# Expert weights in two tables, loaded in two phases, and all gate multiplications on ScalarE

**Profile.** The page is one execution under the profiler, slowest core; times in us unless marked ns, Lnnn a source line. Parts: engine busy times, 40 slices in busy tenths (PEclk is TensorE's granted clock), DMA queues, the critical chain, the costliest instruction groups (busy, mean ns, idle before and its releaser), DMA issues.

```text
span 588.3 us, 13080 instructions
## 1 busy us (share of the span) xinstructions
PE 462.7 (79%) x3793; PEld 445.8 (76%) x3793; DVE 433.6 (74%) x1819; ACT 326.3 (55%) x902; POOL 361.0 (61%) x354
## 2 busy tenths in 40 slices
PE   2769989999998978987619878999998889888000
PEld 2668989899998978887619878999998888777000
DVE  4575785989898897778356586544569899889774
ACT  3132435353635427744227446776789888878432
POOL 2465554364645567777773077777777777277770
PEclk9787989999999999897959889999999999999555
DMA  7898786878788793525945245656766877676541
GB/s 199 256 318 261 268 280 217 259 277 263 261 272 284 226 337 113 204 84 164 332 141 174 80 120 157 181 173 181 213 165 165 225 214 222 166 207 171 165 120 45
DMA packets 127572, 120.04 MB, mean 204 GB/s; under 512 B 8432, under 2 KB 111120, under 8 KB 127376
## 3 DMA queue, kind: packets, MB, share of 16 engines
q1 hardware_dynamic: 117568, 101.73, 55.3%
q0 software_dynamic: 8192, 16.79, 10.1%
q10 hardware_dynamic: 1744, 0.69, 0.5%
HBM read 69.37 MB, written 41.94 MB: 189 GB/s over the span
## 4 chain that ended last, share of the span: by engine, by line
PE 30%; DVE 26%; issue 12%; DMA 12%; ACT 9%; POOL 7%; SPq 3%; DVEq 1%; POOLq 0%; ACTq 0%
PE AG L712 9%; DMA adj_st<-in_adj 7%; POOL gath L479 7%; PE AG L537 7%; PE AG L731 6%; DVE vv L1104 4%; DVE st L1047 3%; DMA pack<-in_L_ffn_b 2%; PE TR L697 2%; DVE sm L1095 2%; PE GP L731 2%; ACT hid L971 2%; SPq L356 2%; ACT xn L794 2%; PE TR L731 2%
## 5 line engine op out<-in xcount | busy, mean ns | idle before, releaser
L469 POOL DMA_INDIRECT expert_inputs<-xhat,pos x128 | 125.7, 982 | 62.3 <-issue 38.6
L479 POOL DMA_INDIRECT gath<-expert_outputs,pos x128 | 127.2, 993 | 49.2 <-issue 48.5
L712 PE MATMUL AG<-pack,hid 128*128 x768 | 122.0, 282 | 9.7 <-DVE ysb L1393 4.9
L712 PEld LDWEIGHTS AG<-pack,hid 128*128 128x128 f32 x768 | 102.2, 194 | 14.5 <-issue 14.0
L537 PE MATMUL AG<-zp,mask_even 128*128 128x258 f32 (+1 forms) x512 | 80.6, 302 | 11.9 <-DVE vv L1104 8.2
L971 ACT ACTIVATE hid<-AG,wc 128x128 f32<-128x128 f32 x224 | 70.3, 369 | 34.9 <-PE AG L731 34.8
L731 PE MATMUL AG<-xsT,wc 128*128 128x128 f32 x448 | 72.1, 286 | 19.0 <-ACT hid L971 9.6
L537 PE MATMUL AG<-zp,mask_odd 128*128 128x258 f32 (+1 forms) x512 | 81.3, 304 | 6.1 <-DVE vv L1104 3.9
L1393 DVE TENSOR_TENSOR ysb<-AG,pack 128x128 f32<-128x128 f32 x192 | 54.9, 286 | 41.6 <-PE AG L712 40.7
L537 PEld LDWEIGHTS AG<-zp,mask_even 128*128 128x128 f32 x512 | 68.7, 199 | 14.2 <-issue 12.8
L731 PEld LDWEIGHTS AG<-xsT,wc 128*128 128x128 f32 x448 | 61.4, 199 | 21.2 <-issue 12.5
(11 more groups left out here) (153 smaller groups left out, 937.8 us busy)
## 6 DMA issues: line engine op xcount, KB each, us to landing
adj_st<-in_adj SPq DMA_DIRECT2D x32, 1024.0 KB, 7.0
expert_inputs<-zero SPq DMA_DIRECT2D x48, 256.0 KB, 7.8
xs<-expert_inputs SPq DMA_DIRECT2D x48, 256.0 KB
expert_outputs<-ysb SPq DMA_DIRECT2D x48, 256.0 KB, 2.5
xhat<-in_x SPq DMA_DIRECT2D x8, 512.0 KB, 8.3
residual<-x1b SPq DMA_DIRECT2D x8, 512.0 KB, 4.5
xhat<-xn SPq DMA_DIRECT2D x8, 512.0 KB, 3.4
out<-h SPq DMA_DIRECT2D x16, 256.0 KB, 3.7
```

The costliest lines, as they stand in the source:

```text
L469: pool.indirect_dma_start(xs_d[g][:, :], bass.IndirectOffsetOnAxis(ap=pos[:, b, k, t:t + 1], axis=0), xhat2[:, b * T + t, :], None).then_i ...
L479: pool.indirect_dma_start(gath[c % 4][:, t * KSEL + k, :], None, y_d[g][:, :], bass.IndirectOffsetOnAxis(ap=pos[:, n // T, k, n % T:n % T ...
L712: m = nc.tensor.matmul(YB[r % 2][:, 0:H], hid[:, r % 4, half, :], pack[:, bass.ds(e, 1), W2C + half * H:W2C + (half + 1) * H] .rearrange(" ...
```

**Starting point.**

| what | value |
|---|---|
| median of 3 runs | 589.09 us (588.92 to 591.35) |
| the profiled execution's own time | 590.07 us |
| its span | 588.3 us |
| PE / PEld busy | 462.7 / 445.8 us (79% / 76%) |
| DVE busy | 433.6 us (74%) |
| ACT busy | 326.3 us (55%) |
| POOL busy | 361.0 us (61%) |
| DMA moved | 120.04 MB, mean 204 GB/s |

**Computes.**

```python
x = x + gnn(layernorm(x), adj)        # x: (8, 1024, 128) float32, adj: (8, 1024, 1024) int32
x = x + ffn(layernorm(x))

# gnn: two convolutions, each  x @ w_root + b + sum over r of (mask_r^T @ x) / deg_r @ w_rel[r],
#      then elu; mask_0 is empty and mask_1 is adj == 1, since both graphs are the same adj
# ffn, for each of the 8192 tokens, 16 experts, 2 of them chosen:
topk_vals, topk_idx = top_k(x @ gate_w + gate_b, 2)
topk_w = softmax(topk_vals)
h = relu(einsum('bsh,ehf->bsef', x, w1) + b1)          # w1: (16, 128, 256)
expert_out = einsum('bsef,efh->bseh', h, w2) + b2      # w2: (16, 256, 128)
sel = take_along_axis(expert_out, topk_idx)
y = x + sum(topk_w * sel)
return layernorm(y) * gamma + beta
```

**Patch.** The tile pack becomes two, w1b1 (first weights and their bias, in the place of adj_st and a little below it) and w2b2 (second weights and b2, in the place of the even mask). The load of w1 is issued in step 7 once the masks are built; those of w2 after the last read of the even mask, and the one of b2 after the first two loads of slots. Each has its own semaphore. ScalarE's copy of b1 into the table and the other waits follow. place_tiles of step 8 moves behind the step's layernorm scalars on VectorE, and a layernorm rsqrt on ScalarE moves behind the first slot evacuation. ScalarE multiplies all eight rows of a quad by their gates, where it did four; VectorE adds by one plain addition where it did four multiply-adds.

```diff
+            graph_phase.enter_context(nc.sbuf_tensor("below_adj_st", [P, E * WCOLS - 2 * T * PW], f32))
+            adj_st = graph_phase.enter_context(nc.sbuf_tensor("adj_st", [P, 2, T, PW], i32))
             mask = [graph_phase.enter_context(nc.sbuf_tensor("mask_even", [P, T, T, P], f32r)), None]
-            adj_st = graph_phase.enter_context(nc.sbuf_tensor("adj_st", [P, 2, T, PW], i32))
-        pack = sb("pack", [P, E, PACK])
+        w1b1 = sb("w1b1", [P, E, WCOLS])
+        w2b2 = sb("w2b2", [P, E, FH * H + H])
...
             keep_x1(NB - 3)
+            sp.wait_ge(dve_mask, NB * PAIRS)
+            sp.wait_ge(act_mask, PAIRS)
+            sp.dma_start(w1b1[:, :, 0:F], w1_d.rearrange("e h f -> h e f")).then_inc(w1_in, 16)
             keep(NB - 3)
             sp.wait_ge(pe_ag, pair_no(1, NB - 1, PAIRS))
-            sp.wait_ge(dve_mask, NB * PAIRS)
-            sp.wait_ge(act_mask, PAIRS)
+            w2_v = w2_d.rearrange("e (c p) h -> c p e h", p=P)
+            sp.dma_start(w2b2[:, :, 0:H], w2_v[0]).then_inc(w2_in, 16)
             keep_x1(NB - 2)
-            sp.dma_start(pack[:, :, 0:F], w1_d.rearrange("e h f -> h e f")).then_inc(pack_in, 16)
-            w2_v = w2_d.rearrange("e (c p) h -> c p e h", p=P)
-            for c in range(FH):
-                sp.dma_start(pack[:, :, W2C + c * H:W2C + (c + 1) * H], w2_v[c]).then_inc(pack_in, 16)
-            sp.dma_start(pack[:, :, B2C:B2C + H], b2_d.partition_broadcast(P)).then_inc(pack_in, 16)
+            sp.dma_start(w2b2[:, :, H:2 * H], w2_v[1]).then_inc(w2_in, 16)
...
             for q in range(2):
                 xs_load(q, 0, q % 2)
+            sp.dma_start(w2b2[:, :, B2C:B2C + H], b2_d.partition_broadcast(P)).then_inc(b2_in, 16)
...
+                    if s == LAG:
+                        pe.wait_ge(w2_in, 16 * FH)
...
+                    if s == 1:
+                        pe.wait_ge(act_yT, NB * 2 - 2)
...
             pe.wait_ge(dve_zlo, NB * 4)
-            pe.wait_ge(act_yT, NB * 2 - 2)
             slot_transposes(0, 0)
             pe.wait_ge(dve_v, 2 * NB * PAIRS)
-            pe.wait_ge(pack_in, 16 * (2 + FH))
...
                     if p == 2 and not conv1:
-                        act.wait_ge(pack_in, 16 * (2 + FH))
-                        nc.scalar.activation(pack[:, :, B1C:B1C + FH], b1c[:], ACT.Copy).then_inc(act_pack, 1)
+                        act.wait_ge(dve_mask, NB * PAIRS)
+                        act.wait_ge(act_mask, PAIRS)
+                        nc.scalar.activation(w1b1[:, :, B1C:B1C + FH], b1c[:], ACT.Copy).then_inc(act_b1c, 1)
...
-            ln_rsqrt(NB + 3, kinds(NB))
...
                 for n in rows:
                     t, k = c * QT + n // KSEL, n % KSEL
-                    if k == 0:
-                        continue
                     m = nc.scalar.activation(gath[c % 4][:, n, :], gath[c % 4][:, n, :], ACT.Copy,
                                              scale=gates[:, t, k:k + 1])
...
-            GATED = {0: (0, 1), 1: (2, 3), 2: (4, 5), 4: (6, 7)}
+            GATED = {0: (0,), 1: (1,), 2: (2, 3), 3: (4, 5), 4: (6, 7)}
...
             slot_evac(0, 0)
+            ln_rsqrt(NB + 3, kinds(NB))
...
-                dve.wait_ge(act_pack, 1)
+                dve.wait_ge(act_b1c, 1)
+                dve.wait_ge(w1_in, 16)
...
-                if placing is not None:
+                if placing is not None and conv1:
                     place_tiles(placing)
...
             ln_rstd(NB + 3, kinds(NB))
+            place_tiles(PLACED[NB])
...
-                for t in range(QT):
-                    n = c * QT + t
-                    link(V.scalar_tensor_tensor(y[:, t, :], y2[:, t, 0, :], gates[:, n, 0:1], xhat2[:, n, :],
-                                                ALU.mult, ALU.add))
+                link(V.tensor_tensor(y, xhat2[:, c * QT:(c + 1) * QT, :], y2[:, :, 0, :], ALU.add))
                 me.wait()
                 V.tensor_tensor(y, y, y2[:, :, 1, :], ALU.add).then_inc(dve_gath, 1)
```

More of the change, by code:

```diff
@@ L42, in gnn_moe_kernel @@
     CT = O0[NG] - C0
-    B1C, W2C, B2C = F, F + FH, F + FH + FH * H
+    B1C, B2C = F, FH * H
     WCOLS = F + FH
-    PACK = F + FH * H + FH + H
     PW = N // PAIRS
@@ L180, in gnn_moe_kernel @@
         conv_w_in, w_in = sem("conv_w_in"), sem("w_in")
-        pack_in = sem("pack_in")
+        w1_in, w2_in, b2_in = sem("w1_in"), sem("w2_in"), sem("b2_in")
         x_in = sem("x_in")
@@ L194, in gnn_moe_kernel @@
         pe_b1, pe_bias = sem("pe_b1"), sem("pe_bias")
-        act_b1, act_pack = sem("act_b1"), sem("act_pack")
+        act_b1, act_b1c = sem("act_b1"), sem("act_b1c")
         pe_xT, pe_hT, pe_yT = sem("pe_xT"), sem("pe_hT"), sem("pe_yT")
@@ L712, in down @@
                     m = nc.tensor.matmul(YB[r % 2][:, 0:H], hid[:, r % 4, half, :],
-                                         pack[:, bass.ds(e, 1), W2C + half * H:W2C + (half + 1) * H]
+                                         w2b2[:, bass.ds(e, 1), half * H:(half + 1) * H]
                                          .rearrange("p o c -> p (o c)"),
@@ L1248, in copy_weights @@
                 wait(dve, act_h, s - (OCT - 1))
-                V.tensor_copy(wc[:, r % OCT, :], pack[:, bass.ds(e, 1), 0:WCOLS].rearrange("p o c -> p (o c)"))\
+                V.tensor_copy(wc[:, r % OCT, :], w1b1[:, bass.ds(e, 1), :].rearrange("p o c -> p (o c)"))\
                     .then_inc(dve_wc, 1)
@@ L1392, in result @@
                 dve.wait_ge(pe_y, s + 1)
+                if s == 0:
+                    dve.wait_ge(b2_in, 16)
                 V.tensor_tensor(ysb[:, u, r % QT, :], YB[r % 2][:, 0:H],
-                                pack[:, bass.ds(e, 1), B2C:B2C + H].rearrange("p o c -> p (o c)"),
+                                w2b2[:, bass.ds(e, 1), B2C:B2C + H].rearrange("p o c -> p (o c)"),
                                 ALU.add).then_inc(dve_y, 1)
```

**Effect.** Run time went down by 1.2%.

| | kernel before | changed kernel |
|---|---|---|
| median | 590.64 us (588.92 to 591.81, 5 runs) | 582.99 us (579.99 to 585.33, 5 runs) |
| ratio to before | 1 | 0.9877, 95% interval 0.9831 to 0.9923 |
| span of the profiled execution | 588.3 us | 578.2 us |
| VectorE / ScalarE busy | 433.6 / 326.3 us | 425.6 / 341.4 us |

What follows compares the result with a forecast made beforehand. It held that two stages matter: the expert phase's start, where every engine stands behind one load, and the combine octets, with ScalarE nearly full. Sum: 589.1 - 12.5 + 4 + 0.8 = 581.4 us; predicted 581, 576 to 587 in 8 of 10.

Steps and rivals of the forecast that it cites:

- The main cause, as forecast: Start of expert phase: all engines stand behind ScalarE's copy of b1, waiting 9.04 us for the last weight load; change removes it.
- 12 to 13 us at the start: Expert phase and its routing start 12 to 13 us earlier; the third group's scatter and gathers can follow by the whole amount.
- some 3 us of tile placing: Start of expert phase: about 3 us of tile placing leaves the way ahead of the layernorm scalars that feed the routing.
- about 0.5 us more in each combine octet, 4 us by octet 19: Combine octets: ScalarE's further gated rows slow each from about 9.8 to 10.2 to 10.3 us; eight count, some 4 us.
- the step that set ScalarE's waits for transposes on top of its busy time: Combine octets: ScalarE's work rises from 8.5 to about 9.7 us; with its waits for transposes, 10.2 to 10.3 us an octet.
- The term that was right: Last quad: ScalarE's four further rows cost 1.28 us, VectorE's 1.15 us shrink to about 0.7; tail grows by 0.8 us.

**Why the prediction was right in time and wrong in two of its steps.**

The time was right: 581 us were forecast, 8.1 us under the 589.1 us known then, and 7.65 us between the medians were measured (582.99 after 590.64). That it was so close is luck: two terms were mis-sized by nearly the same amount, in opposite directions. Too much by some 5 us was counted as gained at the start, and some 4 us were counted as lost in the combine octets where none were.

**The main cause, as forecast.** ScalarE's small copy of b1 into the weight table waited for the last of four weight loads, and VectorE and TensorE stood behind ScalarE. Split waits took that away: the copy came 24.4 us after step 8's projections began before and 15.2 us after, and all that followed moved with it. With the gate multiplications put back, the kernel still had a ratio of 0.9882, so the gain owes nothing to them. With all loads issued as late as before and the rest of the change kept, the third group's scatter came 58.1 us after the projections (57.6 in the changed kernel, 65.0 before), and with the tile placing put back ahead of the scalars it came at 57.0 us, so it is the split of the waits that frees the routing. In the rounds the kernel with the late loads was 0.6% faster than before, not 1.2%, and what the early issue adds is not settled.

**The step that failed: 12 to 13 us at the start.** That term was put together from the 9.04 us wait at the copy of b1 and some 3 us of tile placing ahead of the scalars that feed the routing. It measured 7.4 us at the third group's scatter. The 9.04 us hid 1.8 us that ScalarE spends waiting for VectorE in any case, which leaves 7.3 us (in the kernel before, the exponential behind the copy ran at 296.17 us, and VectorE's input for it was ready at 288.87 us). And the tile placing was moved behind the scalars but not behind the routing, both on VectorE: with it put back ahead, the scalars came 2.8 us later and the scatter 0.6 us earlier. A move in one engine's queue was counted as a removal. TensorE's first matmul did come 13.1 us earlier, but the early octets wait for the routing, and when the fifth octet had begun the lead was 6.9 us.

**The step that failed: about 0.5 us more in each combine octet, 4 us by octet 19.** Eight octets took 77.14 us before, and 75.87 and 76.47 us in two traces after. The prediction took an octet at 9.8 us and expected 10.2 to 10.3; it took 9.6 us before and 9.5 us after. Four more rows on ScalarE did raise its busy share as computed, from 87% to 97%. But the step that set ScalarE's waits for transposes on top of its busy time treated its idle time as fixed. Most of it was slack: its waits for the transposes fell from 5.0 us in eight octets to 1.8. With the gating changed alone in the kernel before, the octets took 76.02 us; with VectorE's four multiply-adds left in place and ScalarE's four further rows added all the same, they took 77.55 us, 1.3 us more than with neither changed in the otherwise changed kernel (76.24 us). So 7 us more work on ScalarE alone cost the eight octets 1.3 us where 4 had been forecast, and that by one trace each, where two kernels with the same work in their octets differ by 0.9 us (77.14 and 76.24). The Trainium skill ("Perfetto Trace Analysis", section "Identifying the Most-Contended Engine") says to take the engine with the highest occupancy as the most contended one and to optimise it first; here the measurement does not bear that out: with ScalarE 97% busy, more than any other engine (TensorE 91%), moving 6.4 us of its work back to VectorE (88% busy then) left the pace within 0.4 us in eight octets (75.87 and 76.24 us). What does set the 9.5 us of an octet was not isolated.

**The term that was right.** The tail was to grow by 0.8 us; it grew by 0.80 us (15.66 after 14.86), nearly all of it by the two durations named: 2.45 for 1.28 us on ScalarE and 0.70 for 1.15 us on VectorE.

**What was not foreseen.** The moved gating costs something in GpSimd's gathers, for which the sum had no term. Changed alone in the kernel before, it made it 0.4% slower (ratio 1.0041, 1.0006 to 1.0075), about 2.4 us. Its trace has 0.7 us more in the last quad and 1.9 us more in the last 48 gathers; but it also ran 2.6 us ahead at their start, so that its end is where it was, and the loss as such rests on the timed rounds.

In sum, by the profiled executions: 7.4 us gained at the scatter and 1.3 us on the way to the last 48 gathers, 0.9 us lost in them and 0.8 us in the tail, 7.0 us in all.

**What to carry to other kernels.**

A small operation that waits for a whole group of loads holds its engine and everything behind it in program order; give each load its own semaphore and let each user wait for what it reads. The gain is not the length of the wait in the profile: subtract what the engine would have waited for next, and follow a moved instruction past every consumer on the same engine before counting it as gained. Idle time of an engine between others' results can be slack, as it was here, so do not add new work to its busy time and call the excess a delay.

**What the runs showed of the hardware.**

A VectorE operation on two 128x512 SBUF operands mostly stretches the issue of a gather on GpSimd that begins inside it. From the time line of the changed kernel:

```profile
557.88 0.69 DVE L1407 TENSOR_TENSOR xh<-xhat,gath 128x512 f32<-128x512 f32 x1 [0.91 <-ACT gath L942]
558.10 1.29 POOL L480 DMA_INDIRECT gath<-expert_outputs,pos  x1 [0.30 <-issue]
558.61 0.69 DVE L1409 TENSOR_TENSOR xh<-xh,gath 128x512 f32<-128x512 f32 x1
...
559.69 0.94 POOL L480 DMA_INDIRECT gath<-expert_outputs,pos  x1 [0.30 <-issue]
```

The gather that starts 0.22 us into the addition takes 1.29 us, the undisturbed one behind it 0.94 us, and these issues are on the path that sets the end. Of the last 48 gathers in all eight traces, 92 of the 114 that began inside such an addition or multiplication took over 1.0 us (median 1.16 us), and 21 of the other 270 (median 0.94 us). The change gives each quad one more such addition (680 ns) in place of four multiply-adds. Among the last 48 gathers, the five traces with it have 15 to 19 issues above 1.0 us and 62.36 to 63.60 us for all, the three without it 9 to 11 and 60.57 to 61.66 us. The longer issues account for the longer stretch: in the kernel before the last 48 issues took 48.28 us in sum and with the gating alone changed 50.20 us, 1.9 us more, as the stretch from the first to the last did. The Trainium skill ("SBUF — State Buffer", section "Who interferes with whom") says that a VectorE instruction with two SBUF inputs contends with a GpSimd instruction that reads SBUF; the trace agrees (1.29 for 0.94 us), as each gather takes its row numbers from pos, which lies in SBUF. That the one further addition per quad is the whole reason for the difference between the two groups was not tested by itself.
